# Moving GpSimd's normalisation, masks and rests, and ScalarE's first-part copies, within a row of a fused attention and expert kernel

**Profiler page.** One profiled execution on the slowest core, in us unless ns is written; L12 is line 12 of the kernel. 1 busy time (PEld: TensorE's weight loads), 2 busy tenths in 40 slices (PEclk: granted clock), 3 DMA queues, 4 the chain that ended last, 5 costly groups with the idle time before them and its releaser, 6 DMA issues. The chain is left out here.

```text
span 674.0 us, 23267 instructions
## 1 busy us (share of the span) xinstructions
PE 567.5 (84%) x8972; PEld 323.5 (48%) x8972; DVE 506.5 (75%) x1001; ACT 416.7 (62%) x546; POOL 465.7 (69%) x797
## 2 busy tenths in 40 slices
PE   2377897998989798898979889897998999889985
PEld 1253453644546364454636445463644546454533
DVE  4499678787868878687877868787786877877722
ACT  1232577666657766665776666676656676767582
POOL 4673768677877767787676778777667867665364
PEclk9995799998989989898999989998988999999998
DMA  5453333453544445344534545453542544453221
GB/s 123 110 141 105 108 87 103 119 153 101 148 121 127 120 128 150 96 142 120 138 117 126 149 102 145 120 146 101 135 135 75 140 126 134 115 144 104 81 56 48
DMA packets 91094, 79.84 MB, mean 118 GB/s; under 512 B 27230, under 2 KB 74846, under 8 KB 90974
## 3 DMA queue, kind: packets, MB, share of 16 engines
q1 hardware_dynamic: 82834, 69.50, 38.2%
q10 hardware_dynamic: 8152, 8.85, 3.9%
HBM read 52.40 MB, written 25.13 MB: 115 GB/s over the span
## 5 line engine op out<-in xcount | busy, mean ns | idle before, releaser
L652 ACT ACTIVATE probs<-ring_ps 128x1024 f32<-128x1024 f32 x288 | 285.8, 1026 | 147.6 <-PE ring_ps L807 142.4
L1098 DVE TENSOR_REDUCE block_max<-ring_ps 128x16 f32<-128x1024 f32 x288 | 339.9, 1214 | 31.7 <-PE ring_ps L846 30.9
L495 POOL TENSOR_SCALAR_AFFINE_SELECT probs<-probs 64x256 f32<-64x256 f32 x512 | 202.9, 413 | 42.1 <-ACT probs L652 15.8
L871 PE MATMUL pv_ps<-probs,v_pad 128*32 128x512 f32 (+7 forms) x2048 | 163.5, 427 | 25.9 <-POOL probs L495 25.1
L807 PE MATMUL ring_ps<-q_stack,k_stack 51*64 51x512 bf16 (+7 forms) x2048 | 119.0, 297 | 28.0 <-DVE block_max L1098 25.3
L846 PE MATMUL ring_ps<-k_stack,q_stack 48*64 48x512 bf16 (+7 forms) x2048 | 120.0, 297 | 0.0
L871 PEld LDWEIGHTS pv_ps<-probs,v_pad 128*32 128x32 f32 x2048 | 51.9, 111 | 103.2 <-issue 58.0
L547 POOL TENSOR_TENSOR rope_b<-rope_a,parts 128x512 f32<-128x512 f32 x31 | 36.0, 1161 | 81.8 <-ACT parts L704 81.8
L807 PEld LDWEIGHTS ring_ps<-q_stack,k_stack 51*64 51x64 bf16 x2048 | 49.4, 108 | 85.3 <-issue 74.4
L837 PE MATMUL ring_ps<-mask 64*64 64x128 bf16 (+1 forms) x1152 | 69.7, 228 | 10.9 <-ACT probs L652 6.9
L672 ACT ACTIVATE hT<-misc_ps,b_sb 128x512 f32<-128x512 f32 x64 | 44.2, 691 | 41.5 <-PE misc_ps L909 41.5
(11 more groups left out here) (78 smaller groups left out, 610.5 us busy)
## 6 DMA issues: line engine op xcount, KB each, us to landing
w_sb<-in_L_ffn_W_dram SPq DMA_DIRECT2D x32, 256.0 KB, 2.9
pv_dram<-pv_sb ACTq DMA_DIRECT2D x30, 256.0 KB
q_parts_dram<-parts SPq DMA_DIRECT2D x64, 96.0 KB, 1.9
k_parts_dram<-parts SPq DMA_DIRECT2D x64, 96.0 KB, 2.0
q_stack<-q_parts_dram SPq DMA_DIRECT2D x64, 96.0 KB
k_stack<-k_parts_dram SPq DMA_DIRECT2D x63, 96.0 KB
x_in<-in_L_attn_x_dram SPq DMA_DIRECT2D x16, 256.0 KB, 4.7
q_stack<-q_parts_dram SPq DMA_DIRECT2D x64, 64.0 KB
```

Of the source, the lines that this page charges most:

```text
L495: pool.affine_select(out=view, in_=view, compare_op=ALU.is_ge, fill=0.0, base=0, pattern=[[0, view.shape[1]], [1, KB]], channel_multiplier ...
L652: nc.scalar.activation(probs[:, k % 9, :], scores_buf(k)[:, :], ACT.Exp, scale=SCALE)\
L871: last = nc.tensor.matmul(pv_ps[32 * p:32 * p + 32, KB * j:S], v_pad[par][:, j, PH * half + p, :], probs[:, ch, col:col + S - KB * j], sta ...
L1098: nc.vector.tensor_reduce(block_max[:, k // 9, k % 9, :], max_buf(k)[:, :].rearrange("q (a c) -> q a c", c=KB), AX.X, ALU.max).then_inc(bl ...
```

**Old kernel.**

| | before |
|---|---|
| median of 3 runs | 675.41 us (672.65 to 678.41) |
| the profiled execution | 675.7 us, span 674.0 us |
| TensorE matmul busy | 567.5 us (84%) |
| VectorE busy | 506.5 us (75%) |
| GpSimd busy | 465.7 us (69%) |
| ScalarE busy | 416.7 us (62%) |
| mean granted TensorE clock | 0.949 of full speed |

**Task.**

```python
xn = _layernorm(x, axis=-1)
x = x + attn(xn, w_qkv, w_out) + ffn(xn, Wr, br, W1, b1, W2, b2)

# attn: q, k rotated by _apply_rope
scores = jnp.einsum('bhqd,bhkd->bhqk', q, k) * scale
scores = jnp.where(causal, scores, jnp.finfo(scores.dtype).min)
out = jnp.einsum('bhqk,bhkd->bhqd', jax.nn.softmax(scores, axis=-1), v)
# ffn: one expert per row
top1 = jnp.argmax(jnp.einsum('bh,he->be', x.mean(axis=1), Wr) + br, axis=-1)
h = jax.nn.relu(jnp.einsum('bnh,bhf->bnf', x, W1[top1]) + b1[top1][:, None, :])
out = jnp.einsum('bnf,bfh->bnh', h, W2[top1]) + b2[top1][:, None, :]
```

**Patch.** On GpSimd, `ln_apply(b, 4)` comes ahead of `rest(b, 0)` in gap 1, the masks of gap 3 ahead of `last_part(b, 0)`, and those of group 0 of the second half, in gap 6, ahead of `rest(b, 1)`. On ScalarE, three copies of parts come one gap earlier.

```diff
 # GpSimd, step()
-                    if c == 3 and has(2) and b != -1:
-                        last_part(b, 0)
                     if c == 5 and has(2) and b != -1:
                         rotate(b, 1)
-                    if c == 6:
-                        if has(0):
-                            mask_group(b, 0, 4)
-                        if has(2) and b != -1:
-                            rest(b, 1)
+                    if c == 6 and has(0):
+                        mask_group(b, 0, 4)
...
                     if c in GROUP_GAP and has(0):
                         mask_group(b, *GROUP_GAP[c])
                     if c == 1:
+                        if has(4):
+                            ln_apply(b, 4)
                         if has(2) and b != -1:
                             rest(b, 0)
-                        if has(4):
-                            ln_apply(b, 4)
+                    if c == 3 and has(2) and b != -1:
+                        last_part(b, 0)
+                    if c == 6 and has(2) and b != -1:
+                        rest(b, 1)
 # ScalarE, step()
-                        if has(2) and b != -1:
-                            part(b, 0, 0)
-                    if c == 2 and has(1) and b != -1:
-                        relu(b, 1, 1 - par, 3)
-                    if c == 3 and has(2) and b != -1:
-                        part(b, 0, 1)
+                    if c == 0 and has(2) and b != -1:
+                        part(b, 0, 0)
+                    if c == 2:
+                        if has(1) and b != -1:
+                            relu(b, 1, 1 - par, 3)
+                        if has(2) and b != -1:
+                            part(b, 0, 1)
                     if c == (3 if b == -1 else 5) and has(1):
                         copy_v(b, par)
-                    if c == 6 and has(2) and b != -1:
+                    if c == 5 and has(2) and b != -1:
                         part(b, 1, 0)
```

**Effect.** New time over old: 0.9658, so faster.

| | before | after |
|---|---|---|
| median | 676.27 us, 4 runs | 652.72 us (650.53 to 655.23), 4 runs |
| ratio | | 0.9658, 95% interval 0.9599 to 0.9717 |
| the profiled execution | 675.7 us, span 674.0 us | 655.23 us, span 653.4 us |
| TensorE matmul busy | 567.5 us | 563.4 us |
| TensorE idle (span less busy) | 106.5 us | 90.0 us |

The kernel is 3.4% faster, 23.5 us. These are lines of the page of the changed kernel: busy time of the engines, then two of the costliest groups with busy time, mean ns, and the idle time before them with its releaser.

A forecast was written before the change was run, and what follows sets the result against it. TensorE was taken to bound the kernel, with a stop in each row. 3.65 us a row on offer, less 1.3 and 0.2 given back, left about 2.2 us in 14 rows: 675.4 - 31 = 644 us, range 626 to 666.

The forecast's parts named there:

- the stop: TensorE's idle 1.95 us in each row before the waiting attention product, for GpSimd's group-1 masks, would go away.
- the clock's: Behind the stop TensorE ran at granted clocks of 0.71 and 0.74; the 1.7 us a row lost should mostly come back.
- the one given back to transfers: TensorE would reach the second half's first scores before SyncE's transfers of the maxima's rows land: 1.3 us a row lost.
- ScalarE's: ScalarE may wait a few tenths for the later rests at gaps 2 and 7, costing 0.2 us net a row.
- the number of rows: The saving of about 2.2 us a row was taken to occur in 14 rows, 31 us.

**Why the prediction was right, and where its steps missed.**

The forecast was 644 us in a range of 626 to 666 us, from a stop of TensorE of 1.95 us in each row. 652.72 us was measured. The direction and the main cause held. Of the four terms of the sum, the stop was right in size, the clock's was far too large, the one given back to transfers didn't occur, and ScalarE's was small; TensorE's longer wait for VectorE was missing, and the number of rows was off. The 14 x 1.7 = 24 us for the clock, of which 4.1 us of busy time came, and the 14 x 1.3 = 18 us given back for a wait that didn't occur partly cancelled, so part of the closeness of 644 to 652.72 us is luck.

**The main cause, shown.** GpSimd idled 2.47 us a row for a copy of ScalarE, then did 3.14 us of normalisation, and only then the masks for which TensorE stopped 1.95 us. The change closes that hole, with other work put in and with the copy made sooner. TensorE's wait for masks fell from 25.1 to 1.9 us over the kernel. With only GpSimd's order in gap 1 changed the kernel took 648.95 us, with only ScalarE's copy moved 643.93 us, and with everything of the change but these two 681.91 us against 676.91 us before. With the changed kernel's GpSimd held for another 2.04 us ahead of the masks, TensorE stopped for 1.09 us again and a row was 1.1 us longer than in the changed kernel.

**The stop of 1.95 us goes away: right, in 12 rows and not 14.** I multiplied by the rows that have a projection. What matters is which rows have a normalisation of a later row, and that ends at row 11. In the trace before, row 12 had no stop, which could have been read before predicting; 14 x 1.95 = 27.3 us is also more than the whole wait of 25.1 us, of which 1.9 us stand in the last row and stayed. 12 x 1.95 = 23.4 us, and the page shows 23.2 us.

**The clock comes back, 1.7 us a row: far too large.** This is the step that failed. I had read that TensorE ran slower behind the stop (in finer windows the granted clock was 0.50 for some 3.4 us there), took the stop to be the cause, and expected the loss mostly to vanish with it. Windows of the kernel before, then of the changed kernel (length, busy time and count of each engine, granted clock, DMA share and GB/s):

```profile
302.40:314.30 11.90, 9.52 (x174) 4.39 (x170) 8.96 (x18) 9.50 (x12) 9.03 (x15) 1.00 0.47 135
314.30:317.80 3.50, 3.50 (x51) 2.12 (x43) 1.70 (x3) 0.64 (x1) 3.12 (x9) 0.52 0.22 27
```
```profile
367.40:404.20 36.80, 33.44 (x564) 19.17 (x560) 31.66 (x62) 26.18 (x34) 29.38 (x50) 1.00 0.49 134
404.20:407.60 3.40, 3.40 (x49) 1.30 (x47) 2.07 (x10) 1.97 (x3) 3.10 (x6) 0.50 0.67 189
```

In the changed kernel the clock falls, where it does, at the turn of a row. TensorE's timeline just ahead of that fall:

```profile
401.00 0.50 PE L907 MATMUL misc_ps<-xnT_hi,w_hi 128*128 128x512 f32 x1 [0.33 <-DVE rope_b L1136]
...
402.66 0.41 PE L807 MATMUL ring_ps<-q_stack,k_stack 51*64 51x512 bf16 x4 [0.69 <-DVE block_max L1098]
...
403.80 0.41 PE L807 MATMUL ring_ps<-q_stack,k_stack 51*64 51x512 bf16 x4 [0.47 <-DVE block_max L1098]
```

Three waits of 0.33, 0.69 and 0.47 us for VectorE stand there. The same three stand at the turn before, from 364.08 us on, and there the clock stayed at 1.00; in the kernel before, two falls came behind such waits. So they don't by themselves bring the fall, and what decides is open. Between rows 1 and 13 the trace before has 12 such stretches and the trace after 8. Windows of rows 1 to 12, before and after:

```profile
105.90:575.49 469.59, 416.77 (x6716) 238.12 (x6708) 370.71 (x716) 309.29 (x408) 348.60 (x594) 0.96 0.45 126
```
```profile
105.06:553.85 448.79, 410.81 (x6716) 233.69 (x6708) 372.33 (x716) 313.05 (x408) 348.71 (x593) 0.97 0.48 132
```

Matmul busy time fell by 6.0 us in these rows, and by 4.1 us over the kernel, where the sum had 14 x 1.7 = 24 us. The mean clocks of the two executions, 0.949 and 0.948, hide this, as ahead of row 1 the clock was 0.89 before and 0.81 after. A fall also costs less than its busy time. This is a row of the changed kernel with such a stretch:

```profile
441.96:479.61 37.65, 34.78 (x563) 19.58 (x563) 30.96 (x62) 26.13 (x34) 29.52 (x52) 0.95 0.50 133
```

It is 0.7 us longer than a row at 1.00 (36.94 us from residual to residual, 37.00 in the window from 330.40 us), with 1.2 us more busy time and 0.8 us less waiting for VectorE. In the kernel with GpSimd held for two additions, with a stop of 0.9 to 1.6 us, mostly 1.09, in each of rows 1 to 11, the clock fell in only three of these rows, each time behind the stop; its mean clock of 0.977 is the highest of all the profiled executions. The Trainium skill, page "TensorE: Matmul & The Clock Gate", section "What's actually happening", names two states, 1.2 and 2.4 GHz, that follow how busy the engine has been; the trace agrees on the two levels, with granted clocks of 0.50 and 1.00.

**A wait for the rows of the maxima, 1.3 us back: not there.** I had TensorE reach the second half's first scores before SyncE's transfers landed, and held that these transfers don't depend on GpSimd. In the changed kernel SyncE issued the last of them by 338.73 + 3.29 = 342.02, and the scores started at 345.39, behind 0.20 us of waiting for VectorE and none for a transfer. TensorE gained only 2.4 us up to this point (from the residual's start 17.3 us before and 15.0 us after) and not 3.65 us. And the transfers came sooner as well: their issue ended 11.6 us behind the residual's start, against 13.0 us before. In rows 1 to 12 of the trace before, SyncE waited nine times, 11.0 us together, for GpSimd's last part of the maxima, which stands behind the normalisation; the row that I read had none of these waits. In the same rows of the changed kernel there are none.

**What took its place: VectorE.** TensorE's wait for block maxima rose from 25.3 to 31.6 us. It is 6.3 us that the sum had at nothing. Most of it goes with one small instruction, VectorE's cast of the maxima's second part (L1126). In the changed kernel, in five of rows 1 to 12, it starts within 0.13 us of the start of GpSimd's subtraction for the queries' rest, takes 1.07 to 1.23 us and ends within 0.05 us of the subtraction's end. In the other seven rows the two don't meet and it takes 0.19 us, as in the row with the lower clock:

```profile
449.08 0.19 DVE L1126 CAST m_parts<-m_rest 64x64 bf16<-64x64 f32 x1
```

TensorE waits 2.6 to 3.9 us for block maxima in each of those five rows and 1.4 to 1.8 us in each of the seven. In the kernel before the cast took 0.31 to 0.49 us in these rows, and with only ScalarE's copy moved at most 0.35 us. So where the rest now runs, it holds up VectorE at times. That is read from the times; no run moved the rest and the cast apart and changed nothing else.

**ScalarE waits a few tenths for the later rests, 0.2 us a row: right in kind.** ScalarE waited 16.9 us for rests over the changed kernel against 2.9 us before, in the row looked at 0.27 us for the queries' rest and 0.94 us for the keys'. It didn't hold up TensorE, whose wait for exponentials fell from 6.9 to 3.3 us. The moves outside gap 1, measured alone, cost 0.7%, about 5 us, and the two edits of gap 1 without them gave 646.5 us where the whole change gave 652.7 us; the intervals of these two ratios just touch. Which of those moves costs it was not separated.

**What to carry to other kernels.**

Where an engine in program order idles for a partner, follow what stands behind the hole: the hole of 2.47 us cost nothing in GpSimd's own account, but the masks behind it stopped TensorE. A hole of this kind can be closed from either side, with other work put in or the awaited work made sooner, and one is enough: try each alone, as here the smallest edit (one copy a gap earlier, 643.9 us) beat the whole change (652.7 us). Don't book a clock loss as recovered because the stop before it goes: here 12 falls became 8, some of them at other places, and in the changed kernel a fall made a row 0.7 us longer with 1.2 us more busy time. When the order of one engine changes, look at what its instructions now run beside: a cast of 0.19 us took 1.1 us next to GpSimd's subtraction. The Trainium skill, page "Perfetto Trace Analysis", section "Optimization Strategies", says that when the matmul engine idles for others, those that block the critical path are the ones to optimise; the trace agrees, as GpSimd blocked TensorE for 25.1 us before and 1.9 us after, with its busy time at 465.7 us in both.

**What the runs showed of the hardware.**

- The granted clock of one program varies between executions: the changed kernel had means of 0.948, 0.968, 0.959 and 0.974 in executions of 655.2, 651.4, 654.0 and 650.5 us. In the profiled ones of the kernel before and the changed kernel the low stretches between rows 1 and 13 took 3.4 us each.
- Two GpSimd additions of 128x512 f32 that read one tile twice took 1.05 us each, where the additions and subtractions of two different tiles took 1.16 to 1.28 us each.
- VectorE's cast of 64x64 from f32 to bf16 took 0.19 us alone and 1.07 to 1.23 us where it started beside GpSimd's subtraction of 128x512 f32, in five rows of the changed kernel; it ended with the subtraction.
